# The layer normalization's reciprocal root moves from the chain of norms' roots on VectorE to a power on GpSimd, with a new order of the work

## What was changed

The two columns of the layer normalization leave the tile `nrm`. VectorE adds epsilon to them in a function of its own (`add_epsilon`), GpSimd raises the sums to the power minus a half (`invert`), and ScalarE's diagonals wait for that instead of the chain. The steps LAST and LAST + 1, which had a chain for these columns alone, have none. In the steps of all four engines the order is new: on VectorE `norm_x` stands ahead of `add_attention`, on TensorE `spread_root` ahead of the second half of the projection and `hidden` ahead of the transposes, on ScalarE `gelu(r, 0)` and `copy_qk(a, 0)` between the squares 0 and 1, and later squares, rotations, sums and raw products are placed anew.

```diff
@@ -670,7 +670,10 @@
         part = sb("part", [P, NUN, UW])
-        nrm = sb("nrm", [P, 3, NUN * UH + TT])
+        nrm = sb("nrm", [P, 3, NUN * UH])
+        var_eps = sb("var_eps", [P, TT])
+        minus_half = sb("minus_half", [P, TT])
+        rstd = sb("rstd", [P, TT])
         qT = sb("qT", [P, QC, T])
...
@@ -704,6 +707,7 @@
             sem("xs_ready"), sem("raw_ready"), sem("squared"), sem("turned"), sem("added"), sem("norm_done"))
+        eps_added, rstd_ready = sem("epsilon_added"), sem("rstd_inverted")
         root_ready, scaled, tq_ready, tq_copied = sem("root_ready"), sem("qk_scaled"), sem("qkT_ready"), sem("qkT_copied")
...
@@ -834,6 +838,7 @@
             nc.gpsimd.memset(ones[:], 1.0)
+            nc.gpsimd.memset(minus_half[:], -0.5)
             nc.gpsimd.memset(center1[:], -1.0 / D).then_inc(center_set, 1)
...
@@ -886,11 +891,17 @@
                 nc.gpsimd.tensor_tensor(p3, p3, nrm[:, 2, UH * u:UH * u + UH].unsqueeze(2).to_broadcast([P, UH, HD]),
                                         ALU.mult).then_inc(scaled, 1)
 
+            def invert(t):
+                pool.wait_ge(eps_added, t + 1)
+                need_apart(pool, dg_ready, t)
+                nc.gpsimd.tensor_tensor(rstd[:], var_eps[:], minus_half[:], ALU.pow).then_inc(rstd_ready, 1)
+
             def top(l):
                 pass
 
             def step(n, b, F, A, C, E, first=None, following=None):
                 later = first is not None and not (isinstance(first, int) and first == 0)
+                t = n - 2
                 if F:
                     prepare(n, b)
                 if isinstance(first, int) and first == 0:
@@ -902,19 +913,20 @@
                     apply_norms(n-1, 1, F)
                     apply_norms(n-1, 2, F)
                     apply_norms(n-1, 3, F)
+                    apply_norms(n-1, 4, F)
                 if F:
                     add_turned(n, 0)
-                    add_turned(n, 1)
-                if A:
-                    apply_norms(n-1, 4, F)
+                if A:
                     apply_norms(n-1, 5, F)
                     apply_norms(n-1, 6, F)
-                if F:
+                    apply_norms(n-1, 7, F)
+                if F:
+                    add_turned(n, 1)
                     add_turned(n, 2)
-                if A:
-                    apply_norms(n-1, 7, F)
-                if F:
                     add_turned(n, 3)
+                if C:
+                    invert(t)
+                if F:
                     add_turned(n, 4)
                 if later:
                     for k in range(3, WPARTS):
@@ -979,10 +991,10 @@
                     src = wide[:, 1, :].rearrange("p (c a q) -> p c a q", c=4, a=2)[:, :, ::-1, :]
                 nc.scalar.activation(dst, src, ACT.Copy).then_inc(ot_copied, 1)
 
-            def diagonals(r, n):
-                act.wait_ge(root_ready, n)
+            def diagonals(r):
+                act.wait_ge(rstd_ready, r + 1)
                 for i in range(TT):
-                    last = nc.scalar.activation(dg[:, i, :], idf[:], ACT.Copy, scale=nrm[:, 2, NORMS + i:NORMS + i + 1])
+                    last = nc.scalar.activation(dg[:, i, :], idf[:], ACT.Copy, scale=rstd[:, i:i + 1])
                 last.then_inc(dg_ready, 1)
 
             def split_high(l, k):
@@ -1028,55 +1040,55 @@
                         split_high(0, k)
                 later = first is not None and not (isinstance(first, int) and first == 0)
                 bt = (b + B - 2) % B
+                if A:
+                    copy_values(a, 2)
                 if C:
                     copy_oT(t, 0)
                     copy_oT(t, 1)
-                if A:
-                    copy_values(a, 2)
+                if E:
+                    diagonals(r)
                 if C:
                     copy_oT(t, 2)
                     copy_oT(t, 3)
                 if A:
                     copy_values(a, 3)
-                if E:
-                    diagonals(r, n)
                 if F:
                     square(n, 0)
-                    square(n, 1)
-                if A:
-                    copy_qk(a, 0)
                 if E:
                     gelu(r, 0)
+                if A:
+                    copy_qk(a, 0)
+                if F:
+                    square(n, 1)
                 if A:
                     copy_qk(a, 1)
                 if E:
                     gelu(r, 1)
-                if F:
-                    square(n, 2)
                 if A:
                     copy_qk(a, 2)
                     copy_qk(a, 3)
                 if F:
-                    square(n, 3)
+                    square(n, 2)
+                if C:
+                    align(t, bt)
                 if E:
                     gelu(r, 2)
-                if C:
-                    align(t, bt)
+                if A:
+                    copy_qk(a, 4)
                 if later:
                     split_high(first, 3)
                 if A:
                     probs(a, 0)
-                    copy_qk(a, 4)
+                if F:
+                    square(n, 3)
+                if A:
                     copy_qk(a, 5)
-                if F:
-                    square(n, 4)
-                if A:
+                    copy_qk(a, 6)
                     probs(a, 1)
                     copy_pT(a, 0)
-                    copy_qk(a, 6)
                     copy_qk(a, 7)
                 if F:
-                    square(n, 5)
+                    square(n, 4)
                 if A:
                     copy_pT(a, 1)
                 if C:
@@ -1092,13 +1104,14 @@
                     probs(a, 2)
                     copy_pT(a, 2)
                 if F:
-                    square(n, 6)
+                    square(n, 5)
                 if A:
                     probs(a, 3)
                     copy_pT(a, 3)
                 if F:
+                    square(n, 6)
+                    square(n, 7)
                     copy_values(n, 0)
-                    square(n, 7)
                     copy_values(n, 1)
 
             walk_layers(act, step)
@@ -1142,19 +1155,18 @@
                 nc.vector.tensor_reduce(nrm[:, 0, UH * u:UH * u + 2 * UH],
                                         sq[:, u % RING:u % RING + 2, :].rearrange("p k (h d) -> p (k h) d", d=HD), AX.X, ALU.add).then_inc(norm_done, 1)
 
-            def roots(n, t, F, C):
-                lo, hi = 0 if F else NORMS, NORMS + TT if C else NORMS
-                v, s, y = (nrm[:, i, lo:hi] for i in range(3))
-                if F:
-                    dve.wait_ge(norm_done, (n + 1) * (NUN // 2))
-                    need(dve, scaled, n * NUN)
-                    last = nc.vector.tensor_scalar(nrm[:, 0, 0:NORMS], nrm[:, 0, 0:NORMS], NORM_FLOOR, None, ALU.max)
-                if C:
-                    dve.wait_ge(var_ready, t + 1)
-                    last = nc.vector.tensor_scalar(nrm[:, 0, NORMS:NORMS + TT], tb[:, 0, 0:TT], EPS, None, ALU.add)
-                step_v.then_wait(last)
-                rsqrt(nc, step_v, v, s, y, root_ready)
+            def roots(n):
+                v, t, y = (nrm[:, i, :] for i in range(3))
+                dve.wait_ge(norm_done, (n + 1) * (NUN // 2))
+                need(dve, scaled, n * NUN)
+                step_v.then_wait(nc.vector.tensor_scalar(v, v, NORM_FLOOR, None, ALU.max))
+                rsqrt(nc, step_v, v, t, y, root_ready)
                 wait_apart(dve, cleared, root_ready, n + 1)
+
+            def add_epsilon(t):
+                dve.wait_ge(var_ready, t + 1)
+                need(dve, rstd_ready, t)
+                nc.vector.tensor_scalar(var_eps[:], tb[:, 0, 0:TT], EPS, None, ALU.add).then_inc(eps_added, 1)
 
             def center(a, g):
                 dve.wait_ge(s_ready, a * NG + g + 1)
@@ -1204,54 +1216,54 @@
                 if first is not None:
                     scale_rotation(first, 0)
                     scale_rotation(first, 1)
+                if E:
+                    norm_x(r)
                 if C:
                     add_attention(t, bt)
+                if F:
+                    rotate(n, 0)
                 if E:
-                    norm_x(r)
-                if F:
-                    rotate(n, 0)
+                    gate(r, 0)
+                if F:
                     rotate(n, 1)
                 if E:
-                    gate(r, 0)
+                    gate(r, 1)
                 if F:
                     sum_squares(n, 0)
-                if E:
-                    gate(r, 1)
-                if F:
                     rotate(n, 2)
-                    rotate(n, 3)
-                if A:
-                    center(a, 0)
                 if E:
                     gate(r, 2)
                 if A:
+                    center(a, 0)
                     center(a, 1)
                 if F:
-                    rotate(n, 4)
+                    rotate(n, 3)
                     sum_squares(n, 2)
```

(165 more changed lines are left out.)

1 line of the change is left out of this document (removed).

## The computation

```python
def local_attention(q, k, v):            # windows of 32 tokens, each sees itself and the one before
    ...
    sim = jnp.einsum('bhwie,bhwje->bhwij', bq, bk2) * QK_SCALE
    sim = jnp.where(mask, -jnp.finfo(sim.dtype).max, sim)
    attn = jax.nn.softmax(sim, -1)
    out = jnp.einsum('bhwij,bhwje->bhwie', attn, bv2)
    return out.reshape(b, h, n, d)

def attn_layer(x, Wqkv, qs, ksc, Wo):
    q, k, v = jnp.split(x @ Wqkv, 3, -1)
    ...
    q = l2norm(q) * qs                   # one root for every token and head
    k = l2norm(k) * ksc
    ...
    q = q * cos * scale + rotate_half(q) * sin * scale
    inv = 1.0 / scale
    k = k * cos * inv + rotate_half(k) * sin * inv
    out = local_attention(q, k, v)
    ...
    return out @ Wo

def ffn_layer(x, g, bln, W1, b1, W2, b2):
    mu = x.mean(-1, keepdims=True)
    var = ((x - mu) ** 2).mean(-1, keepdims=True)
    xn = (x - mu) / jnp.sqrt(var + 1e-05) * g + bln     # the layer normalization of the change
    hg = xn @ W1 + b1
    a, gate = jnp.split(hg, 2, -1)
    return a * jax.nn.gelu(gate, approximate=False) @ W2 + b2

for i in range(DEPTH):                   # 6 layers
    x = attn_layer(shift_tokens(x), ...) + x
    x = ffn_layer(shift_tokens(x), ...) + x
```

## The kernel as it stood

| | before |
|---|---|
| time, median of 3 runs | 2029.13 us (2026.53 to 2038.07) |
| profiled execution, its own time | 2019.82 us |
| its span | 2018.0 us |
| PE busy | 1797.7 us (89%) |
| DVE busy | 1704.1 us (84%) |
| ACT busy | 1317.1 us (65%) |
| POOL busy | 1111.2 us (55%) |
| mean granted clock of TensorE | 0.944 of full speed |

### One profiled run, no edit

How to read it: one execution, slowest core, us unless ns; L and a number is a source line. 1 busy time by engine, 2 the same in 40 slices (tenths; PEclk the granted TensorE clock), 3 DMA queues, 4 the chain that set the end, 5 groups by cost and what they waited for, 6 DMA issues and landing times. The chain is left out here.

```text
span 2018.0 us, 84829 instructions
## 1 busy us (share of the span) xinstructions
PE 1797.7 (89%) x33929; PEld 1431.7 (71%) x33929; DVE 1704.1 (84%) x3031; ACT 1317.1 (65%) x2533; POOL 1111.2 (55%) x1424
## 2 busy tenths in 40 slices
PE   4888871479998999999999999999999999999983
PEld 3555541367877888878888788888788887888872
DVE  6898895577988898989899898989898898989854
ACT  3676671356767677677767777777767676776751
POOL 3000000655667666676757676676857677676720
PEclk8697795799999999999999999999999999999987
DMA  2000000201010211011110111010211101110100
GB/s 70 11 20 31 20 34 19 91 21 40 18 37 20 79 30 37 18 37 60 49 29 27 37 60 49 18 37 18 79 34 33 37 18 48 30 37 18 37 20 21
DMA packets 27860, 72.25 MB, mean 36 GB/s; under 512 B 7139, under 2 KB 12686, under 8 KB 27022
## 3 DMA queue, kind: packets, MB, share of 16 engines
q1 hardware_dynamic: 25726, 70.29, 11.6%
q10 hardware_dynamic: 2064, 1.05, 0.2%
HBM read 21.22 MB, written 5.37 MB: 13 GB/s over the span
## 5 line engine op out<-in xcount | busy, mean ns | idle before, releaser
L877 POOL TENSOR_TENSOR part<-cs 128x256 f32<-128x256 f32 x384 | 281.2, 732 | 416.1 <-DVE cs L1138 416.1
L1138 DVE TENSOR_TENSOR cs<-rawb,rots 128x1024 f32<-128x1024 f32 x384 | 461.6, 1219 | 50.3 <-ACT sq L941 43.6
L886 POOL TENSOR_TENSOR part<-part,nrm 128x512 f32<-128x512 f32 x384 | 396.4, 1059 | 43.7 <-DVE nrm L106 43.7
L878 POOL TENSOR_TENSOR part<-cs 128x256 f32<-128x256 f32 x384 | 281.5, 733 | 0.0
L941 ACT ACTIVATE sq<-rawb 128x512 f32<-128x512 f32 x384 | 231.8, 604 | 74.1 <-PE rawb L1297 72.3
L1142 DVE TENSOR_REDUCE nrm<-sq 128x16 f32<-128x1024 f32 x192 | 232.0, 1208 | 0.0
L1321 PE MATMUL wide<-idf,part 128*128 128x128 f32 x1536 | 224.6, 274 | 4.8 <-ACT qT L950 4.2
L962 ACT ACTIVATE pr<-pr 128x512 f32<-128x512 f32 x192 | 121.6, 634 | 151.7 <-DVE pr L1164 151.5
L1321 PEld LDWEIGHTS wide<-idf,part 128*128 128x128 f32 x1536 | 181.2, 141 | 49.8 <-issue 17.6
L1295 PE MATMUL rawb<-wh,xh 128*128 128x512 f32 x384 | 195.1, 508 | 21.0 <-POOL wl L868 13.0
L1366 PEld LDWEIGHTS wide<-V,pT 64*32 64x32 f32 x12288 | 138.3, 106 | 67.3 <-issue 67.2
(11 more groups left out here) (212 smaller groups left out, 3926.7 us busy)
## 6 DMA issues: line engine op xcount, KB each, us to landing
V<-V SPq DMA_DIRECT2D x96, 390.0 KB, 4.0
stage<-w_qkv_dram SPq DMA_DIRECT2D x6, 1536.0 KB, 8.8
V<-V SPq DMA_DIRECT2D x48, 130.0 KB, 3.5
scratch<-g_osb SPq DMA_DIRECT2D x8, 512.0 KB, 2.7
wo<-w_o_dram SPq DMA_DIRECT2D x6, 512.0 KB, 9.3
w<-w_dram SPq DMA_DIRECT2D x6, 384.0 KB, 3.0
w<-w_dram SPq DMA_DIRECT2D x6, 192.0 KB, 2.9
g_oc<-scratch SPq DMA_DIRECT2D x32, 32.0 KB
```

Source lines behind the costliest of these rows:

```text
L877: nc.gpsimd.tensor_tensor(dst[:, :, 0, :], c[:, :, 0, :], s[:, :, 1, :], ALU.add)
L878: nc.gpsimd.tensor_tensor(dst[:, :, 1, :], c[:, :, 1, :], s[:, :, 0, :], ALU.add).then_inc(added, 1)
L886: nc.gpsimd.tensor_tensor(p3, p3, nrm[:, 2, UH * u:UH * u + UH].unsqueeze(2).to_broadcast([P, UH, HD]), ALU.mult).then_inc(scaled, 1)
L1138: nc.vector.tensor_tensor(dst, src, tab, ALU.mult).then_inc(turned, 1)
```

## A guess before measuring

The prediction took TensorE and VectorE to share the limit of a 32.45 us step; about 0.35 us x 48 = 17 us off 2029 gave 2012 us, range 1978 to 2044.

## Measured

New time over old: 1.0401, so slower.

The changed kernel takes 2113.57 us (median of 4 runs, 2104.51 to 2118.11), against 2032.16 us before in the same comparison. The ratio is 1.0401, with a 95% interval of 1.0355 to 1.0447: it is slower by 4%.

A forecast was written before the change was run, and what follows sets the result against it.

The forecast's parts named there:

- GpSimd has slack, so the power costs nothing: On GpSimd: it waits 415.1 us for rotated columns, so a 128x2 power behind that should cost nothing; no row priced it.
- The normalization (norm_x) can run right behind the chain, and the waits there offer 52 us: On VectorE at each step's start: waits for projection (34.1 us) and spread root (17.9 us) offer at most 52 us.
- the first 34.1 of the 52 us: VectorE's wait right behind the chain of roots, credited to the projection: 34.1 us, counted as recoverable over 48 steps.
- ScalarE's 87.7 us of waits for the chain: On ScalarE: the diagonals would no longer await the chain of roots, a wait of 87.7 us in all.
- The table load and Gelu 0 between the squares hold rotation 1 by 0.7 to 1.0 us: ScalarE's new order puts table load (1.28 us), Gelu 0 and a copy before square 1; rotation 1 waits 0.7-1.0 us more.
- the 0.3 to 0.6 that the forecast took: At the start of a step: the net gain in us expected after rotation 1's longer wait.
- TensorE was read as one of two limits: Per step: TensorE (254.75 us busy of 259.6) and VectorE (233.60 us busy, 3.2 us idle a step) share the limit.
- The way to the other side: Table load between the squares holds rotation 1 and later raw products, some 0.5 us a step, 2053 us; slower: chance 0.20.
- The two short chains at the very end: At the kernel's end: two short root chains vanish, saving some 3 us in all.

## Looking back

### Why the prediction was wrong

The forecast was a gain of 17 us, to 2012 us, from a new order that lets the normalization start right behind the chain of roots. The kernel became 4% slower: 2113.57 us against 2032.16 us.

**The main cause is the new order, in two places.** With the operations of the change in the old order the kernel took 2028.61 us, against 2028.54 us for the kernel before. The larger place, by these times, is GpSimd's power, put ahead of the splits of the next layer's weights while its input, the variance with epsilon added, comes late. With the power behind the splits, and nothing else moved, the time fell from 2113.57 to 2070.19 us (from 1.0401 to 1.0203 times the kernel before, each in its own comparison). The second is the start of each step, where TensorE's first feed-forward product (hidden 0) was put ahead of the transposes and waits for the normalized features. With the transposes ahead of it again, and ScalarE and VectorE ordered to match, the time fell further, from 2070.19 to 2040.97 us. No run moved the transposes alone. Some 10 us above the kernel before are left, and their cause stays open; the trace of that last kernel shows a new wait of TensorE for GpSimd's multiplications, 14.8 us in 50 times.

TensorE's own account of the changed kernel agrees. Over 46 steps with the same matmuls, which took 84 us longer, it waited 43 us more for the normalized features (56.6 against 13.2) and 22 us for the weights, and was busy 17 us longer, with its granted clock at 0.50 for 58 us instead of 7.

**GpSimd has slack, so the power costs nothing.** Right on the price (0.71 us), wrong on the conclusion. The slack was read as a sum, 415.1 us of waits for rotated columns. But GpSimd works in order, so what counts is what stands behind the new wait. At one layer change GpSimd stood 6.34 us before the power with three weight splits behind it. TensorE then waited 4.64 us for the first split, and ran for 6 us at a granted clock of 0.50 (1.2 GHz) after that pause. The step of a layer change took 43.8 to 47.9 us instead of 34.3 to 39.3, and 35.8 to 41.9 with the power behind the splits. The sum had no term for this, and putting it right gave back more than any other edit, 43 us.

**The normalization (norm_x) can run right behind the chain, and the waits there offer 52 us.** Wrong. VectorE's first wait of 0.83 us behind the chain was credited to the projection. In the changed kernel norm_x, which does not need the projection, waits 0.84 us at the same spot. With the residual addition put back in front, that addition waits 0.82 us there, though the projection, which it does need, ended some 0.5 us earlier in the step than before. The wait belongs to the end of the chain and, it seems, to the loop's pass: where VectorE enters its inner loop from outside instead of repeating it, norm_x waited 0.50 us. So nearly all of the first 34.1 of the 52 us was never to be had. The releaser named was just another one, which had ended 0.4 us behind the chain's last instruction and 0.4 us before the wait did. Only the second wait, 0.36 us, could be won. ScalarE's 87.7 us of waits for the chain were worth nothing either: with the operations of the change in the old order they were gone, and the time stayed.

**A term that was missing: VectorE beside GpSimd.** The second instruction of norm_x took 0.41 to 0.42 us in 30 of 48 steps before (1.06 to 1.26 us in 17 of the others), and 1.13 us at the median after. It is held while a GpSimd multiplication runs, and ends 0.1 to 0.2 us behind one. With the residual addition ahead of it, it started 0.31 us later, took 0.82 us and ended at the same place. So moving it forward moved its start and not its end, and the start of a step hangs on its end. The step right behind a layer change shows that twice: in the changed kernel the features were ready 5.02 us after the chain's start and the step took 32.1 us, and with the residual addition put back in front they were ready at 6.04 us and it took 33.1. The Trainium skill, page "SBUF — State Buffer", section "SBUF: two separate sides", names a cause: VectorE and GpSimd share a pair of ports under "an exclusive lock". Whichever starts first holds it for its whole instruction. On VectorE's side it concerns an instruction in a two-port mode, or one with two sources in SBUF while GpSimd's reads SBUF. The traces agree for two sources: a tensor_tensor of that kind, put in for the tensor_scalar, took 1.19 us, and the instruction before it, which reads PSUM, took 0.48. No run shows in which mode the tensor_scalar ran.

**The table load and Gelu 0 between the squares hold rotation 1 by 0.7 to 1.0 us.** Nearly right for what it names: rotation 1 waited 0.65 us. The sum did not follow from it, though: 52 us over 48 steps are 1.1 us a step, less 0.7 to 1.0 leaves 0.1 to 0.4 us, and not the 0.3 to 0.6 that the forecast took. And turning this order back was no cure by itself. With the squares together again on ScalarE and the rotations on VectorE, and TensorE left as changed, the kernel took 2149.28 us, because ScalarE then waited 2.08 us for a transpose that stood behind hidden 0.

**TensorE was read as one of two limits, and then only VectorE was costed.** TensorE was busy for 254.75 of 259.6 us before, so each wait added to it had to be a term. The new order gave it 56.6 us of waits for the normalized features, against 13.2 us before. With the transposes ahead of hidden 0 these waits fell to 8.8 us, and that brought back most of what plain steps had lost: they took 32.34 to 32.52 us instead of 33.0 to 33.2.

**The way to the other side** was named as a held rotation 1, with 2053 us. That it might become slower was a fair warning, but the mechanism was too small: it left out the layer change and TensorE's wait. The two short chains at the very end, put at 3 us, can hardly be seen: from the last full chain to its end the kernel took 86.3 us instead of 87.7, and 88.1 with the operations of the change in the old order.

### What to carry to other kernels

Slack of an in-order engine is not a sum: before a wait is put into its queue, list what stands behind it in every kind of step, the rare ones too, and when its input comes. A wait's releaser is only the last of several, so a wait that is to be recovered must be checked against what else ended within some tenths of a microsecond, above all the engine's own chain and its loop. And when an order is changed, the engine with the least slack is costed first: what does it do while it waits for the thing that was moved forward?

### What the runs showed of the hardware

- A GpSimd power of 128x2 fp32 took 0.71 us (0.692 to 0.716 over 48), about the price of an addition over 128x256 (0.73 us).
- A VectorE instruction of 128x256 whose sources and result all lie in SBUF took 0.41 us alone and up to 1.29 us beside GpSimd's multiplications. Where it was held it ended 0.1 to 0.2 us after one of them: started 0.06 us behind the start of a multiplication it took 1.13 us, started 0.37 us behind it 0.82 us, and started 0.72 us behind it 0.47 us.
- At a pause of 4.64 us TensorE's granted clock fell from 1.00 to 0.50 and stayed there for about 6 us after it, while TensorE was busy. So a pause costs more than its own length: in a stretch of 46 steps with 58 us at 0.50, against 7 us before, the same matmuls kept TensorE busy for 1480.9 us instead of 1463.9.
